# Six key slots with interleaved chunk parts, and five row tiles prepared per next expert

**Profiler page.** One profiled execution on the slowest core, in us unless ns is written; L12 is line 12 of the kernel. 1 busy time (PEld: TensorE's weight loads), 2 busy tenths in 40 slices (PEclk: granted clock), 3 DMA queues, 4 the chain that ended last, 5 costly groups with the idle time before them and its releaser, 6 DMA issues.

```text
span 1180.0 us, 20074 instructions
## 1 busy us (share of the span) xinstructions
PE 1071.7 (91%) x5897; PEld 849.8 (72%) x5898; DVE 671.3 (57%) x1381; ACT 580.2 (49%) x931; POOL 107.7 (9%) x222
## 2 busy tenths in 40 slices
PE   6998989998866089999999999999999999999995
PEld 4674546564521068888889998889999999988994
DVE  6953616661571455666565447776445544576964
ACT  3487797769788243433433333443333233244441
POOL 1000002220224200010001001001000100010101
PEclk9999999999968579999999999999999999999998
DMA  9740001110122433244234224434222522253430
GB/s 302 296 165 1 37 0 72 72 72 0 73 86 81 167 127 108 73 140 148 80 109 152 71 71 137 154 119 157 71 71 71 172 77 86 92 192 107 135 124 22
DMA packets 79511, 126.50 MB, mean 107 GB/s; under 512 B 7765, under 2 KB 40661, under 8 KB 79473
## 3 DMA queue, kind: packets, MB, share of 16 engines
q1 hardware_dynamic: 69025, 100.01, 25.0%
q0 software_dynamic: 8336, 26.01, 6.0%
q10 hardware_dynamic: 2112, 0.01, 0.1%
HBM read 91.62 MB, written 37.90 MB: 110 GB/s over the span
## 4 chain that ended last, share of the span: by engine, by line
PE 57%; issue 3%; DVE 2%; DMA 2%; ACT 0%; POOL 0%; DVEq 0%; POOLq 0%; ACTq 0%; SPq 0%
PE PS L1395 29%; PE PS L1444 26%; DMA xin<-dispatched 2%; PE PS L1383 1%; DVE hh L1071 1%; DVE y_out L1114 1%; DVE xl L1091 1%; ACT relu_out L669 0%; POOL out_dram L489 0%; DVE y_out L1101 0%; DVE w2l L1062 0%; DMA dispatched<-x_all,slot_idx 0%; PE PS L1410 0%; DVE hx L1085 0%; POOL dispatched L478 0%
## 5 line engine op out<-in xcount | busy, mean ns | idle before, releaser
L669 ACT ACTIVATE relu_out<-PS,b1T 128x512 f32<-128x512 f32 (+1 forms) x256 | 137.4, 580 | 432.9 <-PE PS L1395 365.6
L574 ACT ACTIVATE h_ring<-featT,txtT 128x512 f32<-128x512 f32 x400 | 246.9, 710 | 33.6 <-PE PS L1304 33.3
L1395 PE MATMUL PS<-xh,w1h 128*128 (+2 forms) x704 | 234.9, 334 | 9.3 <-DVE xl L1091 5.4
L1395 PE MATMUL PS<-xh,w1l 128*128 (+2 forms) x704 | 234.3, 333 | 0.0
L1395 PE MATMUL PS<-xl,w1h 128*128 (+2 forms) x704 | 234.1, 332 | 0.0
L1071 DVE CAST hh<-relu_out 128x512 fp32r<-128x512 f32 x192 | 82.2, 428 | 251.8 <-ACT relu_out L669 251.8
L1444 PE MATMUL PS<-w2h,hh 128*128 128x512 f32 x506 | 203.0, 401 | 0.0
L1444 PE MATMUL PS<-w2l,hh 128*128 128x512 f32 x506 | 197.9, 391 | 0.0
L1444 PE MATMUL PS<-w2h,hl 128*128 128x512 f32 x506 | 197.6, 391 | 0.0
L1395 PEld LDWEIGHTS PS<-xh,w1h 128*128 128x128 f32 x704 | 133.6, 190 | 19.9 <-issue 12.5
L1395 PEld LDWEIGHTS PS<-xl,w1h 128*128 128x128 f32 x704 | 133.5, 190 | 6.7
(11 more groups left out here) (193 smaller groups left out, 1109.2 us busy)
## 6 DMA issues: line engine op xcount, KB each, us to landing
w1s<-in_L_ffn_w_dram SPq DMA_DIRECT2D x64, 512.0 KB, 4.3
w2s<-in_L_ffn_w_dram SPq DMA_DIRECT2D x64, 512.0 KB, 3.6
dispatched<-blank POOLq DMA_DIRECT2D x1, 10320.0 KB, 33.6
xin<-dispatched SPq DMA_DIRECT2D x7, 1290.0 KB, 7.7
x_all<-in_x_dram SPq DMA_DIRECT2D x8, 1024.0 KB, 14.0
out_dram<-x_all SPq DMA_DIRECT2D x8, 1024.0 KB, 4.8
b2wide<-in_L_ffn_b_dram SPq DMA_DIRECT2D x8, 256.0 KB, 8.1
xin<-dispatched SPq DMA_DIRECT2D x5, 258.0 KB, 3.4
```

Source lines behind the costliest of these rows:

```text
L574: ins = act.activation(h_ring[:, t, c, :], featT[bb % 2][:, c, :], ACT.Tanh, bias=txtT[:, c, bb, col])
L669: ins = act.activation(relu_out[:, f, cols], src, ACT.Relu, bias=b1T[:, ds(j * QF + f, 1)])
L1395: ins = pe.matmul(dst, wt[k][:, c, f * P:(f + 1) * P], xt[:, ds(e % 2, 1), c, a:z].rearrange("p k n -> p (k n)"), start=(c == 0 and m == 0 ...
```

**Old kernel.**

| what | value |
|---|---|
| time, median of 3 runs | 1182.35 us |
| the profiled execution: time, span | 1181.75 us, 1180.0 us |
| busy over the span | TensorE 91%, VectorE 57%, ScalarE 49%, GpSimd 9% |
| 200 to 230 us (attention) | TensorE 26.82 us, ScalarE 28.34 us, granted clock 1.00 |
| 230 to 260 us (attention) | TensorE 28.76 us, ScalarE 20.70 us, granted clock 1.00 |
| 320 to 350 us (last two batches) | TensorE 20.81 us, ScalarE 21.87 us, granted clock 0.66 |
| 600 to 700 us (experts) | TensorE 100.00 us, VectorE 54.74 us |
| 700 to 800 us (experts) | TensorE 97.25 us, VectorE 69.82 us |

**Computes.**

```python
# attention, features = layernorm(x)
txt_proj = einsum('btd,de->bte', ctx, Ws)
feat_proj = einsum('bfd,de->bfe', features, W)
h = tanh(txt_proj[:, None] + feat_proj[:, :, None] + b)      # one 512x512 tile per key
rho = einsum('bftd,d->bft', h, w[:, 0]) + (1 - mask) * NEG
att = softmax(rho)
txt_h = att @ ctx
x = x + tanh(txt_h @ Wcw.T + bcw) * features + tanh(txt_h @ Wcb.T + bcb)
# experts, h2 = layernorm(x): one expert per row, at most 640 rows an expert
idx = argmax(h2 @ gate_w.T + gate_b);  buf[idx, pos] = h2
eout = relu(buf @ w1 + b1) @ w2 + b2                          # 512 -> 2048 -> 512
x = x + gathered(eout) * top_prob * keep
```

**Change tried.** The ring has six slots: a batch's first group uses slots 0 to 3, its later groups slots 4, 5, 2 and 3, and three semaphores replace the one that freed slots. The first pass of a batch makes chunk 0 whole behind its keys, as before; later passes make it in three parts of four products, one behind each of the first three keys. The normalised rows have one buffer for two. VectorE scales the rows of a batch (four instructions) behind the split of a later batch's chunks. In the experts each tile of the next expert is filled once: two, two and one per turn.

```diff
-        h_ring = part(attention, "h_ring", [P, G, DC, S])
+        h_ring = part(attention, "h_ring", [P, G + EXTRA, DC, S])
-        xn = [part(attention, f"xn{k}", [P, NI, D]) for k in (0, 1)]
+        xn = part(attention, "xn", [P, NI, D])
-        FILLS = [s for p in range(NU // 2 - 1) for s in (p, p + 2)]
+        FILLS = [s for p in range(NU // 2 - 1) for s in (p + 2, p)][:NS]
...
             def some_keys(bb, k0, g, which):
                 for t in which:
-                    wait_apart(act, s_hfree, (k0 + g) * G + t + 1)
+                    if t < EXTRA:
+                        wait_apart(act, s_hearly, (k0 + g) * EXTRA + t + 1)
+                        later = min(g, 1) if isinstance(g, int) else (g + (PASSES - 1)) // PASSES
+                        slot = t + G * later
+                    else:
+                        wait_apart(act, s_hlate, (k0 + g) * EXTRA + t - EXTRA + 1)
+                        slot = t
...
-                if bb + 4 < B:
+                if bb + 3 < B:
                     act.wait_ge(s_tfull, (bb + 3) * DC)
-                    normalise(bb + 4)
+                    normalise(bb + 3)
...
                 read_raw(bb + 2)
+                if 1 <= bb:
+                    scale_rows(bb - 1)
...
+            def chunk_part(c2, m):
+
+                wt, xt = ((W_high, xnT_high), (W_low, xnT_high), (W_high, xnT_low))[m]
+                for c in range(DC):
+                    ins = pe.matmul(bankA[c2], wt[:, c, c2 * P:(c2 + 1) * P], xt[:, c, :],
+                                    start=(m == 0 and c == 0), stop=(m == 2 and c == DC - 1))
+                return ins
...
-            def key_products(kk):
+            def key_products(kk, first, spare=False):
                 wait_apart(pe, s_rfree, kk + 1)
                 for t in range(G):
+                    slot = t if first or t >= EXTRA else t + G
                     wait_apart(pe, s_h, kk * G + t + 1)
                     for c in range(DC):
-                        ins = pe.matmul(bankR[c * COL:c * COL + G, :], wsel[:, c, t, :], h_ring[:, t, c, :],
+                        ins = pe.matmul(bankR[c * COL:c * COL + G, :], wsel[:, c, t, :], h_ring[:, slot, c, :],
                                         start=(t == 0), stop=(t == G - 1))
-                    ins.then_inc(s_hfree, 1)
+                    if t >= EXTRA:
+                        ins.then_inc(s_hlate, 1)
+                    elif not first:
+                        ins.then_inc(s_hearly, 1)
+                    elif t == EXTRA - 1:
+                        ins.then_inc(s_hfirst, 1)
+                    if spare and t < 3:
+                        chunk_part(0, t)
...
                 with pe.Fori(0, n) as g:
-                    key_products(k0 + g)
-                    if bb + 2 < B:
-                        pe.wait_ge(s_tfree, (bb + 3) * DC)
-                        project_chunk(0)
+                    with pe.If(g < 1):
+                        key_products(k0 + g, True)
+                        if bb + 2 < B:
+                            pe.wait_ge(s_tfree, (bb + 3) * DC)
+                            for c2 in range(FIRST_CHUNKS):
+                                project_chunk(c2)
+                    with pe.Else():
+                        key_products(k0 + g, False, bb + 2 < B)
                     tokens_first(k0 + g, g)
...
-                    up(e, j + 1, 1, n, b)
+                    done = base + (7 * p + 2) // 4
+                    up(e, j + 1, 1, n, done)
...
-                        with pe.If(p < NU // 2 - 1):
+                        with pe.If(p < NU // 2 - 1 - m):
                             fill(b + m, m, j + 2)
```

More of the change, by code:

```diff
@@ L39, in xattn_moe_kernel @@
     APART = 2
-    assert NG > APART
+    EXTRA = 2
+    PASSES = 32
+    FIRST_CHUNKS = 1
+    assert NG > APART and NG <= PASSES and APART == 2 and G == 2 * EXTRA
     assert DC * COL == P and G <= COL
@@ L143, in xattn_moe_kernel @@
         gw_rows = part(prelude, "gw_rows", [E, D])
+        part(prelude, "apart_from_ring", [P, 504])
         gate_sel = part(prelude, "gate_sel", [P, 2, P])
@@ L147, in xattn_moe_kernel @@
         prelude.close()
-        h_ring = part(attention, "h_ring", [P, G, DC, S])
+        h_ring = part(attention, "h_ring", [P, G + EXTRA, DC, S])
         rho_rows = part(attention, "rho_rows", [P, S])
-        featT1 = part(attention, "featT1", [P, DC, S])
         z = part(attention, "z", [P, NI, T])
         pw = part(attention, "pw", [P, 2, NI, T])
-        part(attention, "apart_from_prelude", [P, 1496])
+        featT1 = part(attention, "featT1", [P, DC, S])
         logit_rows = part(attention, "logit_rows", [P, S])
@@ L231, in xattn_moe_kernel @@
         s_h = sem("tanh_ready")
-        s_hfree = sem("rho_key_done")
+        s_hearly = sem("first_two_keys_of_a_group_done")
+        s_hlate = sem("last_two_keys_of_a_group_done")
+        s_hfirst = sem("first_group_of_a_batch_done")
         s_rfree = sem("bankR_read")
@@ L293, in hidden_col @@
             return s * P if tiles < NS or s < TA else AW + (s - TA) * P
-        FILLS = [s for p in range(NU // 2 - 1) for s in (p, p + 2)]
-        assert sorted(set(FILLS)) == list(range(NS))
+        FILLS = [s for p in range(NU // 2 - 1) for s in (p + 2, p)][:NS]
+        assert sorted(FILLS) == list(range(NS)) and NS == NU // 2 + 1
         PRE_FILLS = B + 2 + 2 * DC
@@ L515, in normalise @@
                 for i in range(NI):
-                    ins = act.activation(xn[n % 2][:, i, :], x_all[:, n, i, 0:D], ACT.Identity,
+                    ins = act.activation(xn[:, i, :], x_all[:, n, i, 0:D], ACT.Identity,
                                          bias=shift_x[:, n, i:i + 1], scale=rstd_x.bitcast(fp32)[:, n, i:i + 1])
@@ L569, in some_keys @@
                 for t in which:
-                    wait_apart(act, s_hfree, (k0 + g) * G + t + 1)
+                    if t < EXTRA:
[5 more added lines that the diff above has]
+                        slot = t
+                    slot = slice(slot, slot + 1) if isinstance(slot, int) else ds(slot, 1)
                     for c in range(DC):
@@ L573, in some_keys @@
                         col = slice(at, at + 1) if isinstance(at, int) else ds(at, 1)
-                        ins = act.activation(h_ring[:, t, c, :], featT[bb % 2][:, c, :], ACT.Tanh,
+                        ins = act.activation(h_ring[:, slot, c, :].rearrange("p k s -> p (k s)"), featT[bb % 2][:, c, :], ACT.Tanh,
                                              bias=txtT[:, c, bb, col])
@@ L580, in keys @@
                     act.wait_ge(s_ffree, DC * (bb + 1))
+                if 0 < bb < B - 1:
+                    act.wait_ge(s_hfirst, bb)
                 with act.Fori(0, n) as g:
@@ L610, in _ @@
                     act.wait_ge(s_lnx, 4)
-                    normalise(3)
                     act.wait_ge(s_ldl, 5 * 16)
@@ L626, in _ @@
             act.wait_ge(s_ffree, DC * B)
+            act.wait_ge(s_hfirst, B - 1)
             some_keys(B - 1, k0, 0, range(G // 2))
@@ L696, in expert @@
                     if not last:
-                        x_high(fill, e + 1, p, 0)
+                        x_high(fill, e + 1, p + 2, 0)
                     w2_high(j, 0, n)
                     if not last:
-                        x_high(fill + 1, e + 1, p + 2, 1)
+                        x_high(fill + 1, e + 1, p, 1)
                     w1_high(j + 2, 0, n + 1)
@@ L705, in expert @@
                 n = (e + 1) * (NU // 2) - 1
-                fill = NS + (e + 1) * len(FILLS) - 2
+                fill = NS + (e + 1) * len(FILLS) - 1
                 w1_high(j + 1, 1, n)
@@ L709, in expert @@
                 if not last:
-                    x_high(fill, e + 1, NU // 2 - 2, 0)
+                    x_high(fill, e + 1, NU // 2, 0)
                 w2_high(j, 0, n)
                 if not last:
-                    x_high(fill + 1, e + 1, NU // 2, 1)
                     w1_high(j + 2, 0, n + 1)
@@ L742, in _ @@
             dve.sem_inc(s_rfree, 1)
-            dve.sem_inc(s_hfree, G)
+            dve.sem_inc(s_hearly, 2 * EXTRA)
+            dve.sem_inc(s_hlate, EXTRA)
             dve.sem_inc(s_yr, 1)
@@ L827, in normalise @@
                 for i in range(NI):
-                    ins = dve.tensor_scalar(xn[n % 2][:, i, :], x_all[:, n, i, 0:D],
+                    ins = dve.tensor_scalar(xn[:, i, :], x_all[:, n, i, 0:D],
                                             mean_x[:, n, i:i + 1], rstd_x.bitcast(fp32)[:, n, i:i + 1],
@@ L878, in _ @@
             moments(pre, [1])
+            dve.wait_ge(s_tfull, DC)
             normalise(1)
@@ L906, in rows_of_group @@
             def rows_of_group(kk):
-                dve.wait_ge(s_hfree, kk * G + 2 * G)
+                dve.wait_ge(s_hlate, kk * EXTRA + 2 * EXTRA)
                 dve.wait_ge(s_row, kk + 1)
@@ L986, in second_rows, with scale_rows @@
                 ep.link(dve.tensor_copy(tokid[:, :], pos[:, 3, :]))
+            def scale_rows(bb):
```

(40 more changed lines are left out.)

**Outcome.** Change in run time: +1.8%.

The changed kernel takes 1205.1 us (median of 4 runs, 1195.4 to 1209.9) against 1182.5 us before: a ratio of 1.018, 95% interval 1.013 to 1.024. Its runs lie further apart than those of before, and in the order of their mean granted clock: 1195.4 us at 0.953, 1204.9 and 1205.3 us at 0.948 and 0.946, 1209.9 us at 0.942. The profiled execution took 1209.85 us with a span of 1208.1 us.

A forecast was written before the change was run, and what follows sets the result against it. TensorE was taken as the limit in experts and attention. Experts minus 8 us, the attention's exchange of waits minus 5.5 us and later row scaling minus 1.5 us summed to minus 15 us: 1167 us, range 1160 to 1174 us.

The forecast's parts named there:

- The length of a later pass: Attention, passes behind a batch's first: 8.6 us on TensorE including the copy wait, so still ahead of ScalarE.
- The wait was right: Attention: the chunk no longer covers the copy behind the fourth key, 1.12 us in each of 13 later passes, 14.6 us.
- key and chunk rows: Profile times used for a later attention pass on TensorE: 3.62 us for keys, 2.9 us for the chunk.
- That exchange: Attention before the last batch: about 20 us of TensorE's tanh waits go, 14.6 us of copy waits come; net minus 5.5 us.
- The parts fill the waits for tanh: Attention: chunk parts fill TensorE's waiting for tanh, 26.5 us, of which about 20 us lie before the last batch.
- The other side: Strongest way to slower: parts miss the waits, 14.6 us of copy waits are added, 1189 us; chance of slower 0.04.
- The experts, minus 8 us: Experts, bound by TensorE: fewer transposes (3.6 us) and less waiting for a split tile (4.5 us) save 8 us.
- The lost transposes: Experts: seven experts lose one fill of four transposes each, 28 in all, taking 3.6 us.
- The wait for a split tile: Experts: the first product's 5.4 us wait for a split tile should mostly go; 4.5 us counted.
- Scaling the rows later: Attention, last step between batches: VectorE reaches the feature copies earlier, minus 1.5 us.
- the step that the forecast counted on for its gain: Attention, later passes: chunk 0 made in parts that fill TensorE's tanh waits, about 20 us before the last batch.

**Why the prediction was wrong.**

The forecast was 1167 us, 15 us faster; the change measured 1205.1 us, 22.6 us slower. The main cause is that later passes, those behind the first of a batch, end on the fourth key with no products behind it. TensorE then waits 1.11 us for VectorE's copy, 13 times, and its clock falls: with the third part of the chunk moved from before the fourth key to behind it, and nothing else, the kernel took 1175.9 us instead of 1205.1. With the chunk put back whole behind the fourth key, and the rest of the change kept, it took 1166.8 us.

**The length of a later pass: this step failed.** The prediction put a later pass at 8.6 us, copy wait included, and concluded that it keeps ahead of ScalarE. It measured 10.02 us where the clock had not fallen, a little more than ScalarE's 9.91 us for four tanh tiles, and more where it had; ScalarE waited for TensorE within the passes. The wait was right: 13 times, 14.4 us in sum against 14.6 forecast. The rest was mis-sized. The key and chunk rows had been read where like products follow each other; taken in turns, three pairs of key and part and a last key cost 7.3 us against 6.4 us for both blocks in the same trace (95.14 to 101.55 us). And the next pass began with a gap of 0.51 us, put at nothing. Twelve passes begin so. With the chunk whole behind the fourth key eight of these gaps are gone, which fits products still queued while TensorE goes round the loop; the other four, behind the first passes of batches 2 to 5, stay even with the whole chunk ahead of them. The Trainium skill ("Runtime: NRT & Kernel Launch", Instruction fetch mechanics) says that a taken branch whose target is not in the two pages held at the time forces a fetch before execution goes on. The gaps of 0.5 to 1.0 us at the ends of passes would fit, but no run here tells a fetch from other work of the sequencer.

In sum, batches 1 to 5 were to lose 20 us of tanh waits and gain 14.6 us of copy waits (5.4 us net, written as 5.5). That exchange came out as 21.2 against 14.4 us; the 11.4 us of late issue and the 27.3 us by which the products took longer, in turns and at the lower clock, had been put at nothing. So the stretch became 31.2 us longer. Nor did a pass have to exceed ScalarE's 9.91 us to be the limit: with the third part behind the fourth key it took 8.77 us, and TensorE waited for tanh only 0.5 us in the five batches together; ScalarE makes six tiles ahead between two batches, where it made four.

**The clock was not in the sum.** The last batch of the kernel before showed passes without a chunk, and its profile a granted clock of 0.66 between 320 and 350 us; the prediction took the 1.12 us wait from there and left the clock. In batches 1 to 5 it fell from 0.98 to 0.90. With four needless products in place of each wait, and passes of the same length, it was 0.99 and the kernel took 1191.7 us: about 13 us of the loss are the clock. The changed kernel's own runs, 1195.4 us at a mean clock of 0.953 to 1209.9 us at 0.942, show that this share varies.

**The parts fill the waits for tanh: right, and worth little.** In batches 1 to 5 those waits, 21.2 us, are gone. But the chunk had been useful where it stood: it covered the copy and the way to the next pass, and it kept the clock up. Idle time there went from 21.8 us to 25.8 us.

**The other side.** The strongest way to a slower kernel was named as parts that miss the waits, 1189 us. The parts did not miss them; the time was lost behind the fourth key and in the clock.

**The experts, minus 8 us: minus 5.4 us.** The lost transposes fit: there are 28 less, which had been put at 3.6 us. The wait for a split tile, of which 4.5 us were to go, went from 5.4 to 3.8 us, so that term was 2.9 us too large.

**The rest of the attention.** Scaling the rows later was to save 1.5 us in the last step between batches. With the chunk whole again that step, from the counts behind batch 5 to the next keys, took 13.1 us (299.43 to 312.54) against 13.6 us before (308.21 to 321.83): half a microsecond. What the rest of the change is worth showed there too: in batches 1 to 5 ScalarE's waits for TensorE went from 29.0 to 16.2 us and TensorE's for tanh from 21.2 to 14.1 us, the stretch was 9.2 us shorter than before, and the kernel took 1166.8 us. That this lies on the forecast is chance: it is a kernel without the step that the forecast counted on for its gain. How the 9.2 us divide between the slots and the order on VectorE and ScalarE was not tried.

The account of batches 1 to 5, by differences between one profiled execution of each of four kernels: 204.5 us with the chunk whole; 7.4 us more with parts behind the first, second and fourth key; 17.6 us more with the third part moved ahead of the fourth key and four needless products in its place; 15.4 us more for the clock, with a wait instead of these: 244.9 us. The changed kernel's profiled execution is its slowest, so the last step is larger here than the 13 us between the medians.

**What to carry to other kernels.**

Work that looks like a filler can cover a hand-over: before moving it, ask what else runs under it, here a copy on another engine and the way round the loop. A pass that ends with a product, a copy on another engine and a use of that copy wants something independent between product and use. And when an idle wait of TensorE is filled at the price of another elsewhere, compare the granted clock as well as the idle sums.

**What was not expected of the hardware.**

- Almost the same idle sum gave different clocks. Before, 21.8 us of idle time in 213.7 us, mostly single waits of up to 1.4 us between key products, went with 0.98; after, 25.8 us in 244.9 us, waits of 1.11 us followed by eight small products of the turned rows and a gap of 0.5 us, went with 0.90. With four products in place of the wait, and the small products and the gap left as they were, it was 0.99, so those two alone hardly lower it. Whether the wait with only one of them would was not tried.
- Float32 key products and float32r parts in turns took 2.10 us a pair, against about 0.89 and 0.95 us each in blocks of their own (3.55 us for four keys, 2.86 us for three parts): some 0.26 us more a pair. Whether the type, the width or the switching itself costs this was not tried.
